# Loading expert and tile numbers without assertions, and starting the inversion between two blocks

## The edit

Two things in `stage_expert_ffn`. The register loads of expert and tile numbers pass a reason for skipping the runtime bounds check, so that no assertion instructions are made for the values. And the first two of the four groups of the first half's inversion stand inside `two_blocks(NBLK)`, on ScalarE (`scale_lanes`) and on TensorE (`invert`), where they stood behind it.

```diff
         def loaded_values(engine, a, h, j, top_value):
-            return nc.values_load_multi_w_load_instructions(a[0:1, h, j:j + AT_ONCE], engines=(engine.engine,), min_val=0, max_val=top_value)[1]
+            return nc.values_load_multi_w_load_instructions(a[0:1, h, j:j + AT_ONCE], engines=(engine.engine,), min_val=0, max_val=top_value,
+                                                             skip_runtime_bounds_check_because="the list of pairs holds experts and tiles of the shapes only")[1]
...
-                def two_blocks(i):
+                def two_blocks(i, between=lambda n: None):
                     normalise(i)
                     normalise(i + 1)
-                    for n in (i, i + 1):
-                        copy_turned(n)
-                        copy_logits(n)
+                    copy_turned(i)
+                    copy_logits(i)
+                    between(0)
+                    copy_turned(i + 1)
+                    between(1)
+                    copy_logits(i + 1)
...
-                two_blocks(NBLK)
-                for g in range(GROUPS):
+                two_blocks(NBLK, between=lambda g: scale_lanes(0, g))
+                for g in range(2, GROUPS):
                     scale_lanes(0, g)
...
-                def two_blocks(i):
+                def two_blocks(i, between=lambda n: None):
                     turn_block(i)
                     route_block(i)
                     turn_block(i + 1)
                     turn_logits(i)
+                    between(0)
                     route_block(i + 1)
+                    between(1)
                     turn_logits(i + 1)
...
-                two_blocks(NBLK)
-                for g in range(GROUPS):
+                two_blocks(NBLK, between=lambda g: invert(0, g))
+                for g in range(2, GROUPS):
                     invert(0, g)
```

## What the kernel has to compute

```python
def _L1_ffn_ref(x, router_w, router_b, W1, b1, W2, b2):
    B, L, D, F, E = (2, 128, 128, 512, 8)
    b, l, d = x.shape
    xf = x.reshape(b * l, d)
    logits = xf @ router_w + router_b
    top1 = jnp.argmax(logits, axis=-1)
    h = jax.nn.gelu(jnp.einsum('td,edf->etf', xf, W1) + b1[:, None, :], approximate=False)
    y_all = jnp.einsum('etf,efd->etd', h, W2) + b2[:, None, :]
    onehot = jax.nn.one_hot(top1, E, dtype=x.dtype)
    yf = jnp.einsum('te,etd->td', onehot, y_all)
    return yf.reshape(b, l, d)
...
x = x + 0.5 * _L1_ffn_ref(_layernorm(x, axis=-1), ...)   # stage ffn_c
x = x + _L1_attn_ref(_layernorm(x, axis=-1), ...)
x = x + 0.5 * _L1_ffn_ref(_layernorm(x, axis=-1), ...)   # stage ffn_d
```

## Baseline

| what | value |
|---|---|
| median of 3 runs | 2236.18 us (2224.65 to 2236.37) |
| profiled execution, its own time | 2223.74 us |
| its span in the profile | 2221.9 us |
| PE busy in the span | 1778.6 us (80%) |
| DVE busy in the span | 1374.2 us (62%) |
| ffn_d, 1972 to 2085 us (first half's pairs): PE, DVE busy; PEclk | 88.20, 62.57 us of 113; 0.89 |
| ffn_d, 2085 to 2201 us (second half's pairs): PE, DVE busy; PEclk | 87.96, 47.09 us of 116; 0.96 |

### Profiler output for the unedited kernel

How to read it: one execution, slowest core, us unless ns; L and a number is a source line. 1 busy time by engine, 2 the same in 40 slices (tenths; PEclk the granted TensorE clock), 3 DMA queues, 4 the chain that set the end, 5 groups by cost and what they waited for, 6 DMA issues and landing times. The chain is left out here.

```text
span 2221.9 us, 32881 instructions
## 1 busy us (share of the span) xinstructions
PE 1778.6 (80%) x8756; PEld 1143.4 (51%) x8756; DVE 1374.2 (62%) x2867; ACT 988.7 (44%) x2220; POOL 910.9 (41%) x668
## 2 busy tenths in 40 slices
PE   4999958888877768887999877776549999877775
PEld 3666623333333235554666546676425665547674
DVE  5555369999999956775555465544764455555443
ACT  2333255665556437763333254443343343454442
POOL 0333328888888732113333225564001110026562
PEclk9999959999999989997999969998769999979997
DMA  3422223433443410005323251121100000231123
GB/s 103 106 56 68 72 83 136 141 133 134 143 142 134 142 54 1 0 0 149 91 61 75 53 147 44 38 79 46 38 1 1 1 0 0 65 112 40 55 85 109
DMA packets 113715, 163.22 MB, mean 73 GB/s; under 512 B 19116, under 2 KB 72712, under 8 KB 113592
## 3 DMA queue, kind: packets, MB, share of 16 engines
q1 hardware_dynamic: 103800, 140.13, 21.4%
q0 software_dynamic: 9648, 21.53, 3.2%
q10 hardware_dynamic: 144, 0.07, 0.0%
HBM read 131.27 MB, written 22.02 MB: 69 GB/s over the span
## 5 line engine op out<-in xcount | busy, mean ns | idle before, releaser
L829 POOL TENSOR_TENSOR scan_dec<-scan_dec,scan_c_all 128x1024 f32<-128x1024 f32 x128 | 300.8, 2357 | 92.7 <-DVE scan_dec L687 92.7
L687 DVE TENSOR_TENSOR_SCAN scan_dec<-scan_dec,ps 128x1024 f32<-128x1024 f32 x128 | 292.8, 2287 | 13.2
L890 PE MATMUL ps<-scan_dec,ident 128*128 128x512 f32 x512 | 253.8, 624 | 1.1 <-ACT Y L785 1.1
L680 DVE TENSOR_TENSOR ps<-scan_dtu,ps 128x1024 f32<-128x1024 f32 x128 | 157.4, 1230 | 24.9 <-PE ps L877 12.3
L781 ACT ACTIVATE scan_dec<-scan_dt,scan_a_neg 128x1024 f32<-128x1024 f32 x128 | 144.8, 1143 | 52.6 <-PE ps L890 42.0
L877 PE MATMUL ps<-scan_bc,scan_sel 128*128 128x512 bf16 x256 | 83.6, 411 | 102.0 <-DVE ps L680 99.3
L274 POOL TENSOR_TENSOR ffn_a_hid<-ffn_a_prod,ffn_a_coef 128x512 f32<-128x512 f32 x64 | 82.7, 1307 | 186.3 <-DMA ffn_a_coef<-expert_rows 101.2
L890 PEld LDWEIGHTS ps<-scan_dec,ident 128*128 128x128 f32 x512 | 101.4, 199 | 94.9 <-issue 72.6
L1734 ACT ACTIVATE ffn_d_hid<-ps,ffn_d_w1e 128x128 f32<-128x128 f32 x312 | 96.0, 374 | 117.3 <-PE ps L1835 117.3
L1734 ACT ACTIVATE ffn_c_hid<-ps,ffn_c_w1e 128x128 f32<-128x128 f32 x312 | 96.0, 374 | 116.4 <-PE ps L1835 116.4
L274 POOL TENSOR_TENSOR ffn_b_hid<-ffn_b_prod,ffn_b_coef 128x512 f32<-128x512 f32 x64 | 82.9, 1309 | 149.6 <-DVE ffn_b_prod L343 89.6
(11 more groups left out here) (484 smaller groups left out, 4276.5 us busy)
## 6 DMA issues: line engine op xcount, KB each, us to landing
scan_c_all<-normalised_rows SPq DMA_DIRECT2D x128, 512.0 KB, 3.7
ffn_a_coef<-expert_rows SPq DMA_DIRECT2D x32, 512.0 KB, 7.8
ffn_b_coef<-expert_rows SPq DMA_DIRECT2D x32, 512.0 KB, 7.9
normalised_rows<-ffn_c_xn SPq DMA_DIRECT2D x16, 256.0 KB, 2.3
ffn_c_yt<-ffn_c_zeros SPq DMA_DIRECT2D x1, 4096.0 KB, 17.3
ffn_c_y_in<-expert_rows SPq DMA_DIRECT2D x16, 256.0 KB, 2.9
normalised_rows<-ffn_d_xn SPq DMA_DIRECT2D x16, 256.0 KB, 2.5
ffn_d_yt<-ffn_d_zeros SPq DMA_DIRECT2D x1, 4096.0 KB, 17.3
```

What stands on the lines that cost most here:

```text
L680: dve.tensor_tensor(two(2), dtu[:, u, :], two(0), ALU.mult).then_inc(inc_done, 1)
L687: dve.tensor_tensor_scan(out=dec[:, n % RS, :], data0=dec[:, n % RS, :], data1=two(2), initial=0.0, op0=ALU.mult, op1=ALU.add).then_inc(sc ...
L829: pool.tensor_tensor(dec[:, n % RS, :], dec[:, n % RS, :], c_all[:, n % CB, :], ALU.mult).then_inc(out_done, 1)
L890: last = pe.matmul(ps[:, 4 + h, :], k.ident[:], dec[:, n % RS, h * BLOCK:(h + 1) * BLOCK], start=n == 0, stop=n == N - 1)
```

## Forecast, written ahead of the run

Expert pairs were taken as bound by a VectorE-TensorE ring: 40 batches x 1.6 = 64 us, times 0.9 is 58, plus 0.7 us per stage from moved groups, about 60 of 2236. Predicted 2176 us, range 2155 to 2196.

## Measured

Run time went down by 4.8%.

| | before | after |
|---|---|---|
| median | 2236.27 us (2224.65 to 2244.39, 4 runs) | 2128.28 us (2122.11 to 2135.58, 4 runs) |
| ratio to before, 95% interval | | 0.9522 (0.947 to 0.9574) |
| span of the profiled execution | 2221.9 us | 2126.4 us |
| instructions in it | 32881 | 31584 |
| batches in ffn_c, first w1e copy to last | 224.7 us | 182.1 us |

The kernel is faster by 4.8%. The two traces differ by 95.5 us, and 86.7 us of that lie in the two stretches between the first and the last w1e copy (the last two lines, read from the starts of these copies in the timeline; a batch is the four pairs whose numbers one load brings).

A forecast was written before the change was run, and what follows sets the result against it.

The forecast's parts named there:

- a ring of VectorE and TensorE: Expert stages: pairs bound by both engines together, not one busy engine; VectorE's register loads hold 15.0% of ffn_d's chain.
- the two engines tie: At every fourth pair: last checks start at 2195.2 on TensorE, 2194.8 on VectorE, so both engines' checks must fall.
- The size of a batch's gain: Four pairs in an expert stage: dropping both engines' checks gains 1.3 to 2.0 us per batch, 1.6 likeliest.
- The discount of 0.9: Factor on both stages' 64 us, from the chain holding 41 of 46.6 us at ffn_d's load line; leaves 58 us.
- The wait that the moved groups were to end: VectorE waiting 0.69 us for the first inversion before marking group 2; its end should gain 0.7 us in each stage.
- The rival: TensorE at half speed for some 45 of 156 pairs eats the 60 us, about 2255 us; slower given 0.02.

## Review

### Why the prediction was wrong

The main cause of the gain is settled. Leaving out the bounds checks alone, with the inversion where it was, took the kernel from 2229.26 to 2132.67 us, 0.9554 of before against the change's 0.9522. Each check held VectorE's sequencer for 0.275 us, and TensorE's for about as long; eight of them held a load of four pairs for 2.2 us, and the shortest such batches (the time from one load of four pairs to the next) fell from 10.30 to 8.07 us.

- **Where the time would come from was right.** It was said that the pairs are bound by a ring of VectorE and TensorE, that the idle 3.1 us before every fourth w1e copy (VectorE's copy of the expert's first weight) are the loads and checks, and that the two engines tie, so both must lose their checks. The runs bear that out: with checks on VectorE alone the kernel took 2222.31 us (0.9971), on TensorE alone 2203.42 us (0.9875).
- **The size of a batch's gain was wrong, and that is the step that failed.** The prediction summed durations, 8 x (183 + 23) ns = 1.65 us of checks, allowed 1.3 to 2.0 us with the gaps, and took 1.6. That is the sum with no gaps at all. The chain of waits puts one check's start 0.275 us after the last one's on VectorE, because 34 ns stand behind each of its two instructions; eight are 2.2 us, and 10.30 - 8.07 = 2.23 us were measured. The rows of before hinted at it: two loads and the checks, by their durations, came to 2.33 of the 3.1 us of idle time, and the rest was left without a cause. The Trainium skill, in "Perfetto Trace Analysis", section "Sequencer-only Instruction", says that the profile reports only the execution of such an instruction and that fetch, decode and pushing a semaphore lie outside it. The trace fits that, with 68 of every 275 ns outside the durations; what fills them, no run shows.
- **The discount of 0.9 was wrong.** It came from the chain's 41 us at the load line beside 46.6 us of durations, as if a tenth of the loads' and checks' time had lain off the path and would give nothing. The trace of before shows what lay off it: at 19 of the 20 loads of ffn_d the chain holds all but 0.33 us of the durations, and that is most of the first TENSOR_LOAD, which runs under VectorE's last addition and which the change kept. No check lay off the path. Without the discount, 38 distances between load and load in the two stages x 2.23 us = 85 us, beside 86.7 measured. That they meet so closely is partly luck: by the same rule the first halves should have lost 44.6 us and lost 41.9, the second halves 40.1 and lost 44.8.
- **The first load of each stage and the moved groups were small.** From the first reduction of the logits to the first w1e copy the two stages lost 7.2 us together: 4.5 us between the first load and the copy, by that load's checks; 2.2 us by the moved groups, for which 1.4 us had been said; and 0.5 us in ffn_c ahead of the load. The wait that the moved groups were to end went as forecast. In ffn_d it was 0.69 us, as read; in ffn_c, for which the same was assumed, it was 1.83 us before, and 1.42 us in the kernel that only left out the checks, which is most of the 0.5 us too.
- **The rival did not come.** It was that the denser work would cost TensorE half of its clock in some 45 of the pairs and eat the gain. In ffn_d the granted clock rose instead, from 0.90 to 0.92 in the first half and from 0.95 to 1.00 in the second. That added little where it can be told apart: above nine times the shortest batch the second halves of ffn_c and ffn_d lost 4.1 and 5.8 us before and 4.2 and 2.5 after. In the first halves, where other work stands beside the pairs, its part was not separated; TensorE's busy time there fell by 5.3 us, of 41.9 us in all.

The sum, by the traces: 86.7 us in the batches, 7.2 us ahead of them, and 1.5 us elsewhere make, before rounding, the 95.5 us between the two spans. The 1.5 us are the balance of two larger differences in stretches that hold none of the change: up to ffn_c's first reduction the trace of after is 6.5 us longer, and from ffn_c's last w1e copy to ffn_d's first reduction 8.1 us shorter. The medians of the first comparison lie 108 us apart, since the traced execution of before was 12 us under its median and that of after at its median; against the median of all 13 later runs of before it is 101 us. Either is far beyond the 60 us forecast.

### What to carry to other kernels

Cost a run of sequencer instructions from start to start in the chain of waits, not by adding durations: the gaps are booked as issue, and here they were a quarter of the whole. Before a share that the chain leaves out becomes a discount, look which instructions it left out: here they were loads that the change kept. Where two engines load the same numbers on a ring, look at the sequencers of both and change both: of the 86.6 us that the batches lost without any check, TensorE's checks alone kept 70.3 and VectorE's alone 85.1. When a row names a releaser that ended microseconds before the waiter began, look at the waiter's own sequencer too: with checks on TensorE alone, the copy named had ended 2.23 us before the matmul, and TensorE's assertions filled that time.

### What the runs showed of the hardware

One bounds check of a loaded value takes 275 ns of VectorE's sequencer (183 + 34 + 23 + 34), four fifths of the load of four values itself (340 ns). On TensorE a check starts 281 ns after the last one (146 + 58 + 18 + 59), though its instructions are shorter: the gaps are longer. Without checks the loads cost almost nothing: in one batch of the second half of ffn_d, the second load starts 0.38 us after the first, both lie under TensorE's matmuls, and TensorE went from one matmul to the next with 0.14 us between them (2051.46 to 2051.60), where it waited 2.73 us in a batch of the kernel before.

What the clock costs a batch stands in the trace of before: in the second halves of the two stages, batches of four pairs at a mean granted clock of 1.00 took 10.3 to 10.9 us, those at 0.85 or 0.86 took 11.4 to 11.9 us.
